# Output product of a quantised gated layer: once a chunk by columns and turned back, in place of once a group

**Profile.** How to read it: one execution, slowest core, us unless ns; L and a number is a source line. 1 busy time by engine, 2 the same in 40 slices (tenths; PEclk the granted TensorE clock), 3 DMA queues, 4 the chain that set the end, 5 groups by cost and what they waited for, 6 DMA issues and landing times.

```text
span 1296.4 us, 22196 instructions
## 1 busy us (share of the span) xinstructions
PE 1094.0 (84%) x9318; PEld 874.6 (67%) x9318; DVE 705.8 (54%) x1397; ACT 418.1 (32%) x679; POOL 204.6 (16%) x178
## 2 busy tenths in 40 slices
PE   6799969898999999999999928999799960899980
PEld 4788846676656587887878717777567750788870
DVE  6677747777666533354454566888677741011102
ACT  3556623673322232130403111221475610111110
POOL 1101112202311100000000023444201115000005
PEclk8899989998999999999999968999899965899995
DMA  8000040000000000000000010000000003977723
GB/s 285 33 2 2 2 201 1 1 1 2 1 1 1 1 1 2 1 2 1 2 1 1 2 41 1 1 1 1 1 2 2 2 1 110 358 292 291 292 88 95
DMA packets 19580, 68.71 MB, mean 53 GB/s; under 512 B 5221, under 2 KB 12006, under 8 KB 13858
## 3 DMA queue, kind: packets, MB, share of 16 engines
q1 hardware_dynamic: 14994, 61.86, 12.8%
q0 software_dynamic: 4496, 5.54, 1.4%
HBM read 59.36 MB, written 8.00 MB: 52 GB/s over the span
## 4 chain that ended last, share of the span: by engine, by line
PE 61%; DVE 21%; ACT 6%; issue 5%; POOL 4%; DMA 2%; SPq 0%; DVEq 0%; POOLq 0%; ACTq 0%
PE ps L819 11%; PE ps L1251 6%; PE ps L1361 5%; PE ps L1354 5%; PE ps L809 5%; PE ps L1236 4%; PE ps L1099 3%; PE ps L1200 2%; PE ps L1213 2%; DVE work L1862 2%; DVE work L1861 2%; DVE stats L1761 2%; PE ps L1302 2%; PE ps L1223 2%; PE ps L903 2%
## 5 line engine op out<-in xcount | busy, mean ns | idle before, releaser
L686 POOL TENSOR_TENSOR var_eps<-moments,c_eps 92x4 f32<-92x4 f32 x31 | 7.5, 243 | 756.9 <-DVE mean L1768 756.8
L1251 PE MATMUL ps<-work,w2a 128*128 128x368 f32 x256 | 80.1, 474 | 3.6 <-issue 3.6
L1709 ACT ACTIVATE work<-ps 128x512 f32<-128x512 f32 x38 | 22.7, 597 | 163.1 <-PE ps L1354 163.1
L1251 PEld LDWEIGHTS ps<-work,w2a 128*128 128x128 f32 x256 | 48.4, 190 | 33.7 <-issue 4.2
L2319 DVE COPY work<-ps 128x256 f32<-128x256 f32 x19 | 8.1, 425 | 91.8 <-PE ps L1345 91.8
L1437 ACT ACTIVATE work<-work 92x736 f32<-92x736 f32 x64 | 52.2, 820 | 15.9 <-DVE work L1862 15.5
L903 PE MATMUL ps<-ident,work 92*92 92x92 f32 x512 | 50.6, 252 | 5.9 <-ACT work L1437 5.0
L1777 DVE TENSOR_TENSOR h<-h,ps 92x1024 f32<-92x1024 f32 x20 | 24.3, 1216 | 55.4 <-PE ps L1260 24.6
L1466 ACT COPY work<-ps 92x736 f32<-92x736 f32 x64 | 46.7, 771 | 24.0 <-PE ps L903 23.5
L903 PEld LDWEIGHTS ps<-ident,work 92*92 92x92 f32 x512 | 43.6, 129 | 15.2 <-ACT work L1437 7.2
L1302 PE MATMUL ps<-wf,work 128*92 128x256 f32 x192 | 48.0, 393 | 6.1 <-DVE h L2228 5.3
(11 more groups left out here) (319 smaller groups left out, 2648.2 us busy)
## 6 DMA issues: line engine op xcount, KB each, us to landing
w2a<-in_W SPq DMA_DIRECT2D x20, 1024.0 KB, 7.1
w<-in_W SPq DMA_DIRECT2D x10, 1024.0 KB, 7.2
wf<-in_W SPq DMA_DIRECT2D x8, 1024.0 KB, 7.4
w2a<-in_w2a SPq DMA_DIRECT2D x1, 4096.0 KB, 12.3
w2a<-in_w SPq DMA_DIRECT2D x2, 1280.0 KB, 5.1
sorted_x<-zrow SPq DMA_DIRECT2D x19, 128.0 KB, 2.2
work<-sorted_x SPq DMA_DIRECT2D x19, 128.0 KB, 7.2
sorted_y<-work POOLq DMA_DIRECT2D x19, 128.0 KB, 5.3
```

Of the source, the lines that this page charges most:

```text
L1251: last = pe.matmul(pb[:, m, 0:CH], wt[:, j, m * P:(m + 1) * P], a2_uv[:, b, j, :], start=(b == 0 and j == 0), stop=(b == 1 and j == 7))
```

**Old kernel.**

- time, median of 3 runs (lowest, highest): 1302.22 us (1301.64, 1302.63)
- profiled execution, its own time: 1298.45 us
- its span: 1296.4 us
- TensorE (PE) busy in the span: 1094.0 us, 84%
- VectorE (DVE) busy: 705.8 us, 54%
- ScalarE (ACT) busy: 418.1 us, 32%
- GpSimd (POOL) busy: 204.6 us, 16%
- stretch from 822 to 855 us, in `ffn2` (33.0 us): PE, DVE, ACT, POOL busy: 30.77, 29.07, 6.61, 15.26 us
- stretch from 888 to 921 us, the end of `ffn2`: PE, DVE busy: 25.65, 22.45 us
- mean granted clock in these two stretches: 1.00 and 0.90
- one silu of ScalarE (L1674), one copy of 128 x 736 out of PSUM (L1390): 0.76, 0.77 us

**Computes.**

```python
def fp4_quant_dequant(x):          # blocks of 16 along the last dimension
    xb = x.reshape(shape[:-1] + (shape[-1] // BLOCK, BLOCK))
    scale = jnp.maximum(jnp.max(jnp.abs(xb), axis=-1, keepdims=True) / 6.0, 1e-12)
    idx = jnp.searchsorted(_MID, jnp.abs(xb / scale))
    return (_GRID[idx] * jnp.sign(xb / scale) * scale).reshape(shape)

gate = fp4_linear(x, w_gate)       # both sides quantised, 256 -> 704
y = fp4_linear(x, w_up)            # 256 -> 704
h = jax.nn.silu(gate) * y
return fp4_linear(h, w_down)       # 704 -> 256
# and outside: h = h + _L2_ffn_ref(_layernorm(h), ...)
```

**Modification.** The transposed hidden rows of the four groups of a chunk are kept side by side (`f2_hT` now has 368 columns a block). After the gate and up products that follow the chunk's last group, TensorE makes the outputs of the whole chunk with the weights as the stationary side: two blocks of 128 features over 368 tokens. ScalarE copies them to `f2_yT`; TensorE turns them back with eight transposes one group later (`back`), and VectorE adds them to h and takes the statistics with `add_to_h`, once a chunk. GpSimd's root of the variance moves one group on.

```diff
--- before.py
+++ after.py
@@ -150,9 +150,13 @@
             if k + 2 < UNROLL * G:
                 yield ("gate", (k + 2) // G, (k + 2) % G)
                 yield ("up", (k + 2) // G, (k + 2) % G)
+            if g == 0 and u > 0:
+                yield ("yr", u - 1)
             if k == UNROLL * G - 1:
                 yield ("xT", u)
-            yield ("y", u, g)
+            if g == G - 1:
+                yield ("y", u)
+        yield ("yr", UNROLL - 1)
 
     U = range(UNROLL)
     return {
@@ -525,7 +529,7 @@
         f2_x_parts = (view(act_parts, 0, 2, KB * CH), xT_low[:, :].rearrange("p u k n -> p u (k n)"))
         f2_w_parts = (view(act_parts, 7936, 2 * KB * I2), view(wf1_parts, 0, 2 * KB * I2))
         f2_silu, f2_h = view(act, 1760, I2, parts=T), view(act, 2464, 2, I2, parts=T)
-        f2_hT = view(act, 3872, I2B, T)
+        f2_hT, f2_yT = view(act, 4424, I2B, CH), view(act, 6640, KB, CH)
 
         q_scratch_w = [view(act, 4424, 1536), view(act, 5960, 1536)] + [view(act, 9032 + 96 * n, 96) for n in range(3)]
         q_scratch_x = [view(w0, 0, 1024), view(w0, 1024, 1024)] + [view(w0o, 96 * n, 96) for n in range(3)]
@@ -732,7 +736,7 @@
                             chain(pool.tensor_tensor(xn, xn, ex, ALU.subtract))
                             pool.tensor_tensor(blk(f2_h[:, k % 2, :]), blk(xn), scales.unsqueeze(2).to_broadcast(
                                 [T, I2 // QB, QB]), ALU.mult).then_inc(h_quant.up(), 1)
-                            if k > G and k % G == 1:
+                            if k > G and k % G == 2:
                                 root(k // G - 1)
                         root(UNROLL - 1)
                         continue
@@ -1279,6 +1283,15 @@
                                             lambda b, kb: f2_w_parts[b][:, at(kb):at(kb) + I2 // 2])
                         done(last, (n, u, g))
 
+                def back(u):
+                    slots.emptied(pe, ("y", u))
+                    pb = slots.take(pe, ("yr", u))
+                    for g in range(G):
+                        for kb in range(KB):
+                            last = pe.transpose(flat(pb, 1024)[0:T, g * D + kb * P:g * D + (kb + 1) * P],
+                                                f2_yT[:, kb, g * T:(g + 1) * T], ident[:, :])
+                    done(last, ("yr", u))
+
                 gate_up(0, 0)
                 gate_up(0, 1)
                 for k in range(UNROLL * G):
@@ -1293,15 +1306,19 @@
 
                     if k + 2 < UNROLL * G:
                         gate_up(*divmod(k + 2, G))
+                    if g == 0 and u > 0:
+                        back(u - 1)
                     if k == UNROLL * G - 1:
                         next_xT(u)
-                    slots.emptied(pe, ("hT", u, g))
-                    pb = slots.take(pe, ("y", u, g))
-                    for ib in range(I2B):
-                        n = min(P, I2 - ib * P)
-                        last = pe.matmul(pb[0:T, 0, 0:D], f2_hT[0:n, ib, :], q_down[0:n, ib, :],
-                                         start=(ib == 0), stop=(ib == I2B - 1))
-                    done(last, ("y", u, g))
+                    if g == G - 1:
+                        pb = slots.take(pe, ("y", u), *(("hT", u, n) for n in range(G)))
+                        for m in range(KB):
+                            for ib in range(I2B):
+                                n = min(P, I2 - ib * P)
+                                last = pe.matmul(pb[:, m, 0:CH], q_down[0:n, ib, m * P:(m + 1) * P], f2_hT[0:n, ib, :],
+                                                 start=(ib == 0), stop=(ib == I2B - 1))
+                        done(last, ("y", u))
+                back(UNROLL - 1)
                 slots.emptied(pe, ("xT", UNROLL - 1))
 
             weights(pe, "attn3")
@@ -1684,11 +1701,15 @@
                         if g == G - 1 and u + 2 < UNROLL:
                             high_part(u + 2)
                     pb = slots.filled(sc, ("hT", u, g))
-                    sc.copy(f2_hT[:, 0:5, :].rearrange("p b t -> p (b t)")[:, 0:CH], pb[:, 0, 0:CH])
-                    sc.copy(f2_hT[:, 4, :], pb[:, 1, 0:T])
-                    free(sc.copy(f2_hT[0:I2 % P, 5, :], pb[0:I2 % P, 1, T:2 * T]), ("hT", u, g))
+                    c = slice(g * T, (g + 1) * T)
+                    sc.copy(f2_hT[:, 0:4, c], pb[:, 0, 0:CH].rearrange("p (b t) -> p b t", b=4))
+                    sc.copy(f2_hT[:, 4, c], pb[:, 1, 0:T])
+                    free(sc.copy(f2_hT[0:I2 % P, 5, c], pb[0:I2 % P, 1, T:2 * T]), ("hT", u, g))
                     if k == UNROLL * G - 1:
                         next_xT(u)
+                    if g == G - 1:
+                        pb = slots.filled(sc, ("y", u))
+                        free(sc.copy(f2_yT, pb[:, :, 0:CH]), ("y", u))
 
             weights(sc, "attn3")
             for _ in loop(sc, "attn3"):
@@ -2222,11 +2243,6 @@
                     v.wait_ge(h_quant.sem, h_quant.at(4 * u + g - 1))
                     to_sum(hg, T, I2, q_scratch_h[g % 2]).then_inc(h_rounded.up(), 1)
 
-                def join(u, g):
-                    pb = slots.filled(v, ("y", u, g))
-                    hc = h[:, groups(Where.i, G * u + g, 1), :].rearrange("p a d -> p (a d)")
-                    free(v.tensor_tensor(hc, hc, pb[0:T, 0, 0:D], ALU.add), ("y", u, g))
-
                 bring(0)
                 hidden(0, 0)
                 bring(1)
@@ -2234,18 +2250,13 @@
                     u, g = divmod(k, G)
                     if k + 1 < UNROLL * G:
                         hidden(*divmod(k + 1, G))
-                    if k > 0:
-                        join(*divmod(k - 1, G))
+                    if g == 1 and u > 0:
+                        add_to_h(u - 1, ("yr", u - 1), False)
                     if g == 0 and 0 < u < UNROLL - 1:
                         bring(u + 1)
                     if g == 1 and u == UNROLL - 1:
                         next_norm(u)
-                    if g == 0 and u > 0:
-                        slots.emptied(v, ("y", u - 1, G - 1))
-                        statistics(u - 1)
-                join(UNROLL - 1, G - 1)
-                slots.emptied(v, ("y", UNROLL - 1, G - 1))
-                statistics(UNROLL - 1)
+                add_to_h(UNROLL - 1, ("yr", UNROLL - 1), False)
 
             weights(v, "attn3")
             Where.stage = "attn3"
```

**Estimate beforehand.** The prediction took TensorE (7.2 us a group) to bound most groups, the chains close behind at 6.85. Boundaries +25, stage end +7 and low clock +1 to +5 us, at their lower end, gave 1335 us, range 1320 to 1348.

**After the run.** Change in run time: +2.6%.

| | before | after |
|---|---|---|
| median of 4 runs (lowest, highest) | 1302.29 us (1301.64, 1302.63) | 1335.28 us (1333.95, 1337.05) |
| span of the profiled execution | 1296.4 us | 1335.3 us |
| TensorE busy in the span | 1094.0 us | 1100.0 us |
| VectorE busy | 705.8 us | 704.5 us |

The changed kernel is slower: ratio 1.0255, 95% interval 1.0237 to 1.0273, +33.0 us between the medians. The two profiled executions lie 38.9 us apart in span. TensorE has fewer products, yet its busy time has not fallen.

The account below looks back on a forecast made before the run.

Parts of the forecast that it names:

- the sign and the mechanism: Slower, chance 0.93: in the changed stage the 7.5 us burst holds back TensorE's next transposes and ScalarE's next silu.
- the saving on TensorE counts little: In the changed stage TensorE has some 13 us less to do, but chains already need 6.85 us a group against 7.2.
- ScalarE's order would hold VectorE for about 9 us a chunk: At chunk boundaries ScalarE copies the burst's output before the next silu, so VectorE starts the second group about 9 us late.
- a chunk would take 40 us in place of 31.5, and the three boundaries cost 25 us: In the changed stage, stepping gave about 40 us a chunk in place of 31.5: +25 us over three chunk boundaries.
- Stepping through the groups: Following the changed stage group by group with profiled durations, which gave about 40 us a chunk.
- The burst was priced at 7.5 us: After a chunk's last group, TensorE makes the chunk's output products at once, taking 7.5 us.
- the end of the stage costs 7 us: At the stage's end a 3.8 us product becomes burst 7.5, copy 0.8, transposes 1.3 or more, all on the path: +7.
- the low clock costs +1 to +5 us: In the changed stage, TensorE's idle gaps of 4 us may bring its lower clock back: +1 to +5 us.
- a fixed 2.3 us: VectorE's subtraction at a chunk's end was taken to last 2.3 us, setting the pace there together with the statistics.

**Why the prediction was right, and where its terms were off.**

The measured time, 1335.28 us, is where the prediction had it (1335), and the sign and the mechanism hold. Its terms were not all of the right size, and that they add up to the measured time within 0.3 us is partly luck.

**The main cause of the slowdown of 33.0 us is a pair: the output products of a chunk come in one burst of 8 us on TensorE, and ScalarE waits for the burst before it issues the next silu.** With the silu put ahead of the wait and nothing else changed the kernel took 1319.93 us, 18.3 us above the kernel before in the same job: 14.7 of the 33 us are gone. With the burst then cut to two of its twelve products it took 1304.88: another 15.1 us. What is left, 3.3 us (ratio 1.0027, interval 1.0016 to 1.0038), is the rest of the change and the short bursts. The two causes depend on each other: with the short burst the order costs 6.9 us. In the traces of these two runs the last burst stands on the path at its full length (7.7 us of burst cut, 7.7 us gained), while at the three boundaries, with the silu first, cutting some 20 us of burst gained 11.1. Together that is more than 15.1 us; the next stage's first products gave part of it back, with 6.85 us in place of 5.19.

**That the saving on TensorE counts little.** The prediction said that 13 us less work for TensorE would hardly show: a group's way through VectorE and GpSimd (9.0 us), its transposes and the products of the group after next come to about 13.7 us, which two groups share, so 6.85 us each, against 7.2 us of TensorE. The products fell from 48.0 to 35.3 us, not to 30, and the transposes added 4.2: 8.5 us less, not 13. The stage became 37.5 us longer in the two traces. With ten of the twelve products of a chunk left out and the silu put first, TensorE had far less to do than in the kernel before, and the kernel was still no faster (1304.88 against 1301.6 us). Two things stood in the way there, and no run separates them. The way through the four engines is one: where the transposes and products between them ran at the high clock, the transposes of one group started 14.4 us behind those of the group two before it (824.31 to 838.74), as in the kernel before (802.29 to 816.72), though TensorE now waited 2.1 and 0.8 us for GpSimd. The low clock is the other: it was 0.82 to 0.84 there, and most gate and up products on the chain took 4.8 to 6.3 us in place of 3.86. The prediction counted the clock only as a loss after idle gaps, and not as what takes back a saving on TensorE.

**That ScalarE's order would hold VectorE for about 9 us a chunk.** In the trace VectorE stood 9.07 us at the first boundary and 12.4 at another, 33.3 us in three, so 11.1 on average. In the kernel before, one added wait of ScalarE for the last output product of a chunk, without burst or columns, cost 11.0 us between the medians (ratio 1.0075, interval 1.0052 to 1.0099, so 7 to 13 us); the chunk grew by 3.5 us, at three boundaries. VectorE waited 13.6 us in all for the silus that stood behind this wait: a wait that ScalarE takes for one unit delays what it issues behind it.

**That a chunk would take 40 us in place of 31.5, and the three boundaries cost 25 us.** It takes 41.7 and 41.6 in place of 31.3, and from the first group's transposes to the last group's it is 28.8 us more. Stepping through the groups fell short by 1.6 us a chunk. The burst was priced at 7.5 us from the busy time of such products in another stage; the rows of the burst show 8.02. The rest agrees with the clock: the gate and up products ahead of the second and third burst took 5.31 and 4.81 us in place of 3.85, and with extra products on TensorE in its waits, which held the clock there, the bursts were 40.4 us apart, 1.2 us less. The prediction had the clock as a term of its own, so the 28.8 us hold part of it.

**That the end of the stage costs 7 us.** It costs 8.7 (15.5 us from the last transposes to the next stage's first product, 6.8 before). The last burst follows a wait of TensorE for GpSimd of 9.5 us and takes 9.77 us, not 7.5 (8.29 with the extra products ahead of it); before, the one group's product there took 3.8. Nothing hides this end: product, copy of 0.8 us, transposes of 1.1 us and sum of 1.2 us follow one another.

**That the low clock costs +1 to +5 us.** The granted clock was 1.00 in the middle of the stage before and 0.88 after; in the kernel after, the transposes of a group took 1.18 us, at the 1.2 GHz level, behind each of the eight waits of TensorE of 4.0 to 9.5 us for GpSimd, and 0.64 to 0.70 us, at 2.4 GHz, behind a wait of at most 0.94 us or none. With TensorE kept busy by extra products in these waits the granted clock rose to 0.96 and 1.00 in the stage's second half, the products ahead of the second and third burst fell to 3.85 us, and the median was 1331.78 us, 3.5 us less, in an interval (1.0191 to 1.0253) that overlaps that of the changed kernel (1.0237 to 1.0273). In the trace of that run the stage was 4.8 us shorter from the first burst on, but the first burst itself came 2.9 us later, behind products at the low clock. With fewer extra products (5 in place of 9 ahead of most groups concerned) it was 1335.85. So the 3.5 us agree with the term and do not prove it. The Trainium skill, "TensorE: Matmul & The Clock Gate", section "HAM oscillation — how this bites in real kernels", describes this: short work between long waits starts at the low clock each time. By that rule the trace agrees, with 1.18 us against 0.69 us for the same six transposes.

**Where the sum was lucky.** The terms came to +33 to +37 us, and the forecast took the lower end; the spans of the profiled executions differ by 38.9 us and the medians by 33.0. The profiled execution of the kernel before took 1298.45 us, 3.8 under its median, and that of the kernel after 1337.05, 1.8 above its own. The boundaries (25 for 28.8 us in the traces) and the end (7 for 8.7) were each put too small, in part because the low clock, a term of its own in the sum, acts in both, and the scatter of single executions is as large as these errors.

**What to carry to other kernels.**

Work gathered into one piece holds up whatever stands behind it in each engine's order (here the last burst by its full length, those at the boundaries by about half of theirs once the silu went first), so read from the timeline what each engine issues next after it waits for the piece, and put the units that other engines need soon (here the silu) ahead of that wait. A saving of busy time on the busiest engine is worth little where two interleaved chains through four engines already take nearly as long as that engine does; look too at whether the idle time that it makes lowers the clock. Price a moved wait by itself: one added wait in the old kernel cost 11 us with nothing else changed.

**What the runs showed of the hardware.**

Some elementwise operations of VectorE and GpSimd kept each other waiting, and who came first decided. The operation of GpSimd on 92 x 704 (L732, now L736) takes 1.67 us alone. In the timeline before, VectorE's subtraction (858.76) started 0.18 us behind GpSimd's operation (858.58) and took 2.30 us; in the kernel after the subtraction came first:

```profile
835.35 0.91 DVE L2226 TENSOR_TENSOR xT_low<-w,work_rounded 128x736 fp32r<-128x736 f32 x1
835.51 2.29 POOL L736 TENSOR_TENSOR w<-w 92x704 f32<-92x704 f32 x1 [11.71 <-DVE w L2122]
...
837.88 1.38 POOL L737 TENSOR_TENSOR work<-w,w0o 92x704 f32<-92x704 f32 x1
838.13 1.17 DVE L2114 TENSOR_SCALAR w0o<-w0o 92x44 f32<-92x44 f32 x1
```

The subtraction took 0.91 us, and GpSimd 2.29: the end of the first (836.26) plus 1.67 us is about its end (837.80). The operation on 92 x 44, 0.18 us elsewhere, lasted 1.17 us, to 839.30, just past the end of GpSimd's (839.26). In the kernel after this operation took 1.17 or 1.38 us in 7 of 15 groups of the stage, in the kernel before 1.06 or 1.18 us in 3 of 16: moving the work changed which operations meet, and this too lengthens a group's way. What it cost in time was not measured. The prediction had priced this subtraction at a fixed 2.3 us; it was a wait of 1.4 us and work of 0.9. The Trainium skill, "SBUF — State Buffer", section "Terms", says that the two engines share a pair of ports which one of them holds for a whole instruction while the other blocks; these rows agree, with 0.91 against 2.30 us for the same subtraction.
